# Mamba and FFN on eight cores: first tile rearranged, row norms by pairs of chunks, dt over four partition groups

### What does this kernel compute?

```python
normed = _layer_norm(x, ln_gamma, ln_beta)            # x: (8, 4096, 1024)
zxbcdt = normed @ W_in + b_in                         # z 2048, xs 2048, B 64, C 64, dt 8
dt = softplus(dt_part + dt_bias);  A = -exp(A_log)
decay = exp(dt * A);  dtx = dt[..., None] * xs
h = decay * h + dtx (outer) B;  y = h . C             # a scan over 4096 steps, 8 heads
out = ((y + D_skip * xs) * silu(z)) @ W_out + b_out
x = _layernorm(x + (x + out))
x = _layernorm(x + gelu((x @ U1) @ V1 + b1) @ U2 @ V2 + b2)
```

### What was edited?

- Start: seven of nineteen constant loads move behind the first seven weight loads (one of them goes away); VectorE waits for constants only where it first uses them; the rows of tile 0 are loaded into `r` itself, which serves both the first norm and the residual, and its features by ScalarE's queue; VectorE scales and shifts four of eight feature blocks of tile 0, GpSimd the other four.
- Weight parts: the load of part i+1 is issued ahead of the work on part i; the second pair of rows of tile 1 is loaded behind part 11 and no longer behind part 5.
- Norms: `ln_rows` normalises two chunks at a time, with three Newton steps for the inverse square root where there were four. The second pair of the middle norm stands behind `steps` of the next tile.
- dt: the eight matmuls write four partition groups, two matmuls each; VectorE adds the four.
- The third x product stands ahead of the next tile's broadcast.

```diff
     def sync_program(e):
         for dst, src in (
             (ident[:], dident.ap()), (ones[:], dones.ap()), (gam[:], dgam.ap()), (bet[:], dbet.ap()),
-            (wdt[:], dwdt.ap()), (wbc[:], dwbc.ap()), (bz[:], dbz.ap()), (bBs[:], dbB.ap()),
-            (bCs[0:64], dbC.ap()), (bCs[64:128], dbC.ap()), (bdt[:], dbdt.ap()), (dtb[:], ddtb.ap()),
-            (Acol[:], dalog.ap()), (Dbc[:], AP(ddsk, 0, [[0, 128], [1, 8]])), (mask[:], dmask.ap()),
-            (bxb[:], AP(dbx, 0, [[0, 128], [1, 2048]])), (bob[:], AP(dbo, 0, [[0, 128], [1, 1024]])),
-            (b2b[:], AP(db2, 0, [[0, 128], [1, 1024]])), (b1[:], db1.ap()),
+            (wdt[:], dwdt.ap()), (wbc[:], dwbc.ap()), (bdt[:], dbdt.ap()), (dtb[:], ddtb.ap()),
+            (Acol[:], dalog.ap()), (bBs[:], dbB.ap()), (bCs[64:128], dbC.ap()), (bz[:], dbz.ap()),
         ):
             e.dma_start(out=dst, in_=src).then_inc(d_res, 16)
         for n, ((tensor, place), _, _) in enumerate(stream):
             if n == n_first:
                 for i in range(2):
                     e.wait_ge(d_ts[i], 16 * 12)
+            if n == RING:
+                for dst, src in (
+                    (mask[:], dmask.ap()), (Dbc[:], AP(ddsk, 0, [[0, 128], [1, 8]])),
+                    (bxb[:], AP(dbx, 0, [[0, 128], [1, 2048]])), (bob[:], AP(dbo, 0, [[0, 128], [1, 1024]])),
+                    (b2b[:], AP(db2, 0, [[0, 128], [1, 1024]])), (b1[:], db1.ap()),
+                ):
+                    e.dma_start(out=dst, in_=src).then_inc(d_late, 16)
...
             for k in range(8):
-                mm = e.matmul(ps(6, pn=8), wdt[:, k, :], uT[j % 2][:, k, :], start=(k == 0), stop=(k == 7))
+                mm = e.matmul(ps(6, p0=32 * (k % 4), pn=8), wdt[:, k, :], uT[j % 2][:, k, :], start=(k < 4), stop=(k >= 4))
...
             x_product(j, 0, 1)
             ffn_out(j - 1)
             x_product(j, 0, 2)
+            x_product(j, 0, 3)
             if j + 1 < NT:
                 ln_broadcast(j + 1)
-            for n in first[2:] + rest:
+            for n in first[3:] + rest:
...
             e.tensor_scalar(rs[:, cs].bitcast(I32), nv[:, cs].bitcast(I32), -0.5, float(0x5F3759DF), ALU.mult, ALU.add)
             e.tensor_scalar_mul(nv[:, cs], nv[:, cs], -0.5)
             e.drain()
-            for _ in range(4):
+            for _ in range(3):
...
-        def moments(c, src):
-
+        def ln_rows(c, done):
+
+            e.drain()
             for i in range(2):
-                e.bn_stats(bst[:, c, i, :], src[:, i * 512:(i + 1) * 512])
-            e.drain()
-            e.bn_aggr(mv[:, c, :], bst[:, c, :, :].rearrange("p a b -> p (a b)"))
-            rsqrt(slice(c, c + 1))
-
-        def normalise(c, done):
-            e.drain()
-            e.tensor_scalar(r[:, c, :], r[:, c, :], mv[:, c, 0:1], rs[:, c:c + 1],
-                            ALU.subtract, ALU.mult).then_inc(done, 1)
+                for h in range(2):
+                    e.bn_stats(bst[:, c + i, h, :], r[:, c + i, h * 512:(h + 1) * 512])
+            e.drain()
+            for i in range(2):
+                e.bn_aggr(mv[:, c + i, :], bst[:, c + i, :, :].rearrange("p a b -> p (a b)"))
+            rsqrt(slice(c, c + 2))
+            for i in range(c, c + 2):
+                e.tensor_scalar(r[:, i, :], r[:, i, :], mv[:, i, 0:1], rs[:, i:i + 1],
+                                ALU.subtract, ALU.mult).then_inc(done, 1)
...
         def ln1(j):
             for c in range(NC):
-                e.wait_ge(d_xst[c % 2], 16 * (2 * j + c // 2 + 1))
+                if j:
+                    e.wait_ge(d_xst[c % 2], 16 * (2 * (j - 1) + c // 2 + 1))
+                    rows = xst[c % 2][:]
+                else:
+                    e.wait_ge(d_row[c], 16)
+                    rows = r[:, c, :]
                 for i in range(2):
-                    st = e.bn_stats(bst[:, c, i, :], xst[c % 2][:, i * 512:(i + 1) * 512])
-                st.then_inc(v_st, 1)
+                    st = e.bn_stats(bst[:, c, i, :], rows[:, i * 512:(i + 1) * 512])
+                if j:
+                    st.then_inc(v_st, 1)
             e.drain()
...
             e.drain()
+            if j == 0:
+                e.wait_ge(d_res, 16 * n_res)
...
@@ -643,6 +656,9 @@
             e.drain()
             e.tensor_scalar(dtx, ps(6, pn=8), bdt[:], None, ALU.add)
             e.drain()
+            for g in range(1, 4):
+                e.tensor_tensor(dtx, ps(6, p0=32 * g, pn=8), dtx, ALU.add)
+                e.drain()
             e.scalar_tensor_tensor(dtn, dtx, -1.0, dtx, ALU.mult, ALU.min).then_inc(v_na, 1)
...
             e.drain().then_inc(v_qt, 1)

         ln1(0)
+        e.tensor_add(bdt[:], bdt[:], dtb[:])
+        e.wait_ge(s_pro, 1)
+        e.tensor_scalar_mul(Acol[:], Acol[:], -1.0)
+        e.wait_ge(s_rm, 1)
+        e.wait_ge(d_xf0, 16)
+        for f in range(4, 8):
+            e.tensor_tensor(uT[0][:, f, :], uT[0][:, f, :], Rb, ALU.mult)
+            e.drain()
+            e.tensor_tensor(uT[0][:, f, :], uT[0][:, f, :], Mb, ALU.add).then_inc(v_u, 1)
         steps(0)
...
         for c in range(NC):
             o_out(0, 3, c)
-            ln_row(c, v_x1)
+            if c == 1:
+                ln_rows(0, v_x1)
         for j in range(1, NT):
             steps(j)
+            ln_rows(2, v_x1)
             z_add(j, 0, 5)
...
@@ -889,14 +914,12 @@
             x_sum(j, 0, 1)
             ffn_sum(j - 1, 0)
             ffn_sum(j - 1, 1)
-            ln_row(0, v_out)
             ffn_sum(j - 1, 2)
-            ln_row(1, v_out)
+            ln_rows(0, v_out)
             ffn_sum(j - 1, 3)
             x_sum(j, 0, 2)
-            ln_row(2, v_out)
+            ln_rows(2, v_out)
             x_sum(j, 0, 3)
-            ln_row(3, v_out)
             x_sum(j, 0, 4)
...
             o_sum(j, 3, 6)
-            ln_row(0, v_x1)
+            ln_rows(0, v_x1)
             o_sum(j, 3, 7)
-            for c in range(1, NC):
-                ln_row(c, v_x1)
         j = NT - 1
+        ln_rows(2, v_x1)
         x1_copies(j)
         q_copies(j)
         ffn_sum(j, 0)
         ffn_sum(j, 1)
-        ln_row(0, v_out)
+        ln_rows(0, v_out)
         ffn_sum(j, 2)
-        ln_row(1, v_out)
         ffn_sum(j, 3)
-        ln_row(2, v_out)
-        ln_row(3, v_out)
+        ln_rows(2, v_out)
...
         def affine(j):
-            for f in range(8):
-                e.wait_ge(g_u, 8 * j + f + 1)
+            for f in ((4, 0, 5, 6, 1, 7, 2, 3) if j == 0 else range(8)):
+                if j == 0 and f >= 4:
+                    e.wait_ge(v_u, f - 3)
+                else:
+                    e.wait_ge(g_u, max(8 * j - 4, 0) + f + 1)
                 e.activation(uT[j % 2][:, f, :], uT[j % 2][:, f, :], AF.Identity, scale=gam[:, f:f + 1],
                              bias=bet[:, f:f + 1]).then_inc(s_uT, 1)
...
+        e.dma_start(out=uT[0][:], in_=AP(dxf, 0, [[SEQ, 128], [128 * SEQ, 8], [1, T]])).then_inc(d_xf0, 16)
...
         def scaled(j):
             e.wait_ge(s_rm, j + 1)
-            e.wait_ge(d_xf, 16 * (j + 1))
+            if j:
+                e.wait_ge(d_xf, 16 * j)
+            else:
+                e.wait_ge(d_xf0, 16)
             u = uT[j % 2]
-            for f in range(8):
+            for f in range(8 if j else 4):
                 e.tensor_tensor(u[:, f, :], u[:, f, :], Rb, ALU.mult)
             e.drain()
-            for f in range(8):
+            for f in range(8 if j else 4):
                 e.tensor_tensor(u[:, f, :], u[:, f, :], Mb, ALU.add).then_inc(g_u, 1)
...
         def combine(i):

             t = tw[i % 2]
+            if 1 <= i < 23:
+                load_part(i + 1)
             e.wait_ge(d_tl[i % 2], 16 * (i // 2 + 1))
             e.tensor_tensor(t[:, 0], t[:, 1], t[:, 0], ALU.subtract)
             e.tensor_tensor(t[:, 1], t[:, 3], t[:, 1], ALU.subtract)
@@ -1157,8 +1190,6 @@
             e.tensor_tensor(t[:, 2], t[:, 2], t[:, 3], ALU.subtract).then_inc(g_tw, 1)
             e.wait_ge(g_tw, i + 1)
             e.dma_start(out=parts(i)[1], in_=t).then_inc(d_ts[i % 2], 16)
-            if i + 1 < 24 and i:
-                load_part(i + 1)
...
-        for c in range(2):
-            load_rows(0, c)
-        load_features(0)
-        for c in range(2, 4):
-            load_rows(0, c)
+        for c in range(NC):
+            e.dma_start(out=r[:, c, :], in_=AP(dx, c * 128 * D, [[D, 128], [1, D]])).then_inc(d_row[c], 16)
         scaled(0)
         load_part(0)
         load_part(1)
@@ -1208,17 +1235,16 @@
         weighted_b(0, 0)
         spread(0, 1)
         load_features(1)
-        load_residual(0)
         load_rows(1, 0)
         load_rows(1, 1)
         weighted_b(0, 1)
         for i in range(0, 6):
             combine(i)
-        load_rows(1, 2)
-        load_rows(1, 3)
         spread(0, 2)
         for i in range(6, 12):
             combine(i)
+        load_rows(1, 2)
+        load_rows(1, 3)
         weighted_b(0, 2)
         for i in range(12, 18):
             combine(i)
```

(33 more changed lines are left out.)

### Where does the old version spend its time?

How to read it: one execution, slowest core, us unless ns; L and a number is a source line. 1 busy time by engine, 2 the same in 40 slices (tenths; PEclk the granted TensorE clock), 3 DMA queues, 4 the chain that set the end, 5 groups by cost and what they waited for, 6 DMA issues and landing times.

```text
span 4282.2 us, 38072 instructions; the slowest of 8 cores (4266.8 to 4282.2 us)
## 1 busy us (share of the span) xinstructions
PE 3984.3 (93%) x12320; PEld 2156.8 (50%) x12320; DVE 1666.8 (39%) x3381; ACT 578.0 (13%) x786; POOL 634.4 (15%) x705
## 2 busy tenths in 40 slices
PE   3996599999999999999999999999999999999977
PEld 1442254555546554465545555455554655456533
DVE  1230361644525443533516336154443444243322
ACT  1100011010210102120120202101021010201011
POOL 2334530200102001100102001020010200100000
PEclk8998799999999999999999999999999999999988
DMA  4564442443334433433334433244333443243321
GB/s 127 182 210 169 136 167 84 158 146 119 123 108 149 146 108 118 152 128 133 99 118 160 141 129 127 87 158 144 118 123 117 149 145 110 74 163 131 130 69 49
DMA packets 152559, 557.26 MB, mean 130 GB/s; under 512 B 16752, under 2 KB 17136, under 8 KB 152240
## 3 DMA queue, kind: packets, MB, share of 16 engines
q1 hardware_dynamic: 116784, 420.47, 30.1%
q0 software_dynamic: 35584, 134.36, 9.2%
HBM read 512.69 MB, written 42.07 MB: 130 GB/s over the span
## 4 chain that ended last, share of the span: by engine, by line
PE 82%; DVE 7%; DMA 4%; DVEq 3%; issue 2%; POOL 1%; ACT 1%; POOLq 1%; SPq 0%; ACTq 0%
PE PS L357 15%; PE PS L314 15%; PE PS L330 14%; PE PS L420 10%; PE PS L411 10%; PE PS L399 3%; DMA S<-wst 2%; PE PS L471 2%; PE PS L507 2%; PE PS L450 2%; PE PS L437 1%; PE PS L481 1%; PE PS L280 1%; PE PS L489 1%; PE PS L473 1%
## 5 line engine op out<-in xcount | busy, mean ns | idle before, releaser
L411 PE MATMUL PS<-PT,ring 128*128 128x512 f32 x1024 | 480.5, 593 | 7.6 <-ACT PT L1040 7.6
L420 PE MATMUL PS<-Hs,ring 128*128 128x512 f32 x1024 | 480.5, 593 | 4.3 <-ACT Hs L1046 4.3
L314 PE MATMUL PS<-uT,ring 128*128 128x256 f32 x1792 | 406.9, 383 | 5.7 <-DVE xs L776 5.7
L788 DVE TENSOR_TENSOR r<-PS,r 128x1024 f32<-128x1024 f32 x196 | 240.0, 1225 | 419.6 <-PE PS L357 418.3
L357 PE MATMUL PS<-ring,sz 128*128 128x512 f32 x896 | 401.4, 597 | 0.0
L330 PE MATMUL PS<-ring,uT 128*128 128x512 f32 x896 | 392.5, 592 | 0.0
L314 PEld LDWEIGHTS PS<-uT,ring 128*128 128x128 f32 x1792 | 342.8, 192 | 67.3 <-issue 21.2
L314 PE MATMUL PS<-S,ring 128*128 128x256 f32 x1344 | 314.2, 392 | 46.9 <-ACT sz L1001 46.4
L411 PEld LDWEIGHTS PS<-PT,ring 128*128 128x128 f32 x1024 | 193.9, 190 | 255.0 <-issue 255.0
L420 PEld LDWEIGHTS PS<-Hs,ring 128*128 128x128 f32 x1024 | 193.9, 190 | 251.8 <-issue 251.8
L314 PEld LDWEIGHTS PS<-S,ring 128*128 128x128 f32 x1344 | 264.8, 198 | 88.1 <-issue 49.8
(11 more groups left out here) (131 smaller groups left out, 4094.4 us busy)
## 6 DMA issues: line engine op xcount, KB each, us to landing
ring<-wst SPq DMA_DIRECT2D x460, 512.0 KB, 3.7
ring<-wt SPq DMA_DIRECT2D x336, 512.0 KB, 3.7
S<-wst POOLq DMA_DIRECT2D x24, 1024.0 KB, 8.2
wt<-S POOLq DMA_DIRECT2D x24, 1024.0 KB, 5.4
xst<-x POOLq DMA_DIRECT2D x32, 512.0 KB, 8.7
uT<-xf POOLq DMA_DIRECT2D x8, 2048.0 KB, 12.0
abc<-scr POOLq DMA_DIRECT2D x32, 512.0 KB, 4.8
r<-x POOLq DMA_DIRECT2D x8, 2048.0 KB, 11.4
```

What stands on the lines that cost most here:

```text
L314: mm = e.matmul(ps(bank, 256, i * 256), w[:, k * 256 + i * 128:k * 256 + (i + 1) * 128], operand(n, uT[j % 2], su, k, 4), start=(n in (1, ...
L411: mm = e.matmul(ps(m % 4), w1[m // 4][:, o:o + 128], PT[:, k, :], start=(k == 0), stop=(k == 1))
L420: mm = e.matmul(ps(6 + mt), w2[m // 4][:, o:o + 128], Hs[m % 2][:], start=(m == 0), stop=(m == 31))
L788: e.tensor_tensor(dst, p, dst, ALU.add).then_inc(v_op, 1)
```

### How long did it take before?

| What | Value |
|---|---|
| Profiled execution, its own time | 4283.71 us |
| Span of the slowest core (all: 4266.8 to 4282.2 us) | 4282.2 us |
| TensorE matmuls, busy | 3984.3 us (93%) |
| VectorE, busy | 1666.8 us (39%) |
| ScalarE and GpSimd, busy | 578.0 us (13%) and 634.4 us (15%) |
| Granted TensorE clock, mean of the slowest core | 0.972 of full speed |
| Shares of the chain that ended last | TensorE 82%, VectorE 7%, DMA 4% |
| Load of one weight part, from issue to landing | 8.2 us |
| Store of one weight part, from issue to landing | 5.4 us |
| First dt matmul starts | 78.07 us |
| First dt matmul of tile 1 starts | 559.74 us |

### Did it help?

The kernel now needs 3.2% less time.

The changed kernel takes 0.9681 of the time of the kernel before (95% interval 0.9656 to 0.9706), 3.2% less. Its undisturbed runs lie between 4143.88 and 4151.96 us; the median of all six is 4151.52 us.

A forecast was written before the change was run, and what follows sets the result against it. TensorE was taken to set the end almost everywhere, idling mostly for five waits that the change touches. Terms 32 + 36 + 36 + 46 + 13 + 16 = 179 us, taken as 175, gave 4109 us (4065 to 4175).

The forecast's parts named there:

- dt over four groups: Seven tile boundaries: dt's groups run side by side, dt falls from 7.0 to about 1.9 us, 36 us in all.
- The reading that foretold it: State update, halves in different column groups: busy 8.7 us for 64 passes, about half the one-after-another time at dt's rate.
- The dt steps ahead of two norms: Boundaries: with two norms behind the dt chain, ScalarE's first evictions come early enough to remove 46.4 us of waits.
- The stretch behind the FFN: The x product ahead of the broadcast covers most of the broadcast's 15.6 us wait, saving 13 us.
- Tile 0 behind its start: Tile 0's 85.5 us stall, ending when GpSimd has combined eighteen weight parts, shrinks; 36 us taken after the late rows.
- 2.7 us less per part, some 45 in all: GpSimd's weight parts in tile 0: a load issued one part ahead waits only for the previous part's store.
- The late rows: Tile 1's rows load behind the twelfth part; VectorE and the next broadcast wait, so 36 us is taken, not 45.
- The start: Rows and features load first, VectorE takes half the features; first broadcast near 30 us, not 51.8; dt 32 us earlier.
- The ends: Last tile's norms by pairs, 23.5 us of wait, lose 8; final output norms as much; 16 us together.

### Why was the prediction right in direction and too large?

The kernel became 3.2% faster, and the main cause is the boundary between tiles: from dt's first matmul to the FFN's first transpose TensorE spends 246.5 us in seven boundaries in place of 344.3, 97.9 of the 131.8 us between the two profiles. The prediction forecast 175 us less, at 4109 us, with a range (4065 to 4175) that holds the 4143.88 to 4151.96 us measured. That it holds them is in part luck: two terms were wrong by 51 and 21 us, and gains that were not counted, 16 us at the boundaries and 12 us in tiles 1 to 6, made up for part of that. Term by term:

- **dt over four groups, forecast 36 us at the boundaries: right.** The 16 passes took 1.9 us in place of 7.0. With dt in one group again and the three adds away, each boundary took 40.3 us in place of 35.2, so 5.1 us times seven, 36 us, came back in full. The reading that foretold it was rough: the state update, with two column halves, was said to be busy about half of what one after another would take; its 8.7 us are 62% of the 14.0 us of 64 passes at half of dt's 7.0 over 16. The Trainium skill, TensorEngine Tiling (Array Packing), section Theoretical Speedup, gives up to 4 times for a small dimension of 32 or less; here it was 7.0 over 1.9, 3.7 times.

- **The dt steps ahead of two norms, forecast 46 us: the right mechanism, too small a size.** With the second pair of the middle norm put back ahead of dt, the wait for ScalarE's first evictions returned (5.6 us a tile) and the three boundaries that could be read grew by 7.8 us each; six of them make 47. Without dt's 36 us the boundaries gave 62 us. Of these, 46.4 are the waits, as forecast, and 14.5 are slower passes, which the sum put at nothing: behind each wait the next 32 passes of TensorE took 8.52 to 9.86 us in place of 7.07, at a granted clock of 0.50 (1.2 GHz). By parts of the change, 47 of the 62 go with the place behind dt, and the other 15 are left to the shorter norms, by pairs and with three Newton steps; no run took these alone.

- **The stretch behind the FFN, forecast 13 us saved by the third x product ahead of the broadcast: the step that failed.** The broadcast's wait of 15.6 us went as forecast. But the sum put at nothing what the output norms, which now finish sooner, release on GpSimd, and the seven stretches from the FFN's output product to the scan grew from 420.3 to 458.4 us. The output rows are stored sooner, and GpSimd's scaling of the next tile's features, which stands behind those stores, starts 24.1 us behind the output products in place of 36.1. It now meets VectorE ahead of the fifth x sum (VectorE's adding up of the fifth x product): in tile 6 a copy of two columns took 10.28 us while GpSimd multiplied. TensorE waited for this sum, 48.7 us in six tiles, and was slower behind each wait (9.75 us for 16 passes in place of 7.03 in tile 6). With that scaling held until the fifth x sum, the copy took 0.16 us, the wait was gone, the stretches took 394.8 us and the kernel 4093.67 us. So the collision costs 64 us on the slowest core and 44 to 56 us on the other seven, and the new order by itself saves 25 us there (420.3 less 394.8). That it is the norms that let GpSimd start sooner is read from the traces (the last store of the rows is issued 16.4 us behind the output products in place of 27.7); no run put the norms or the x product back alone.

- **Tile 0 behind its start, forecast 36 us: 15.3.** GpSimd's chain of weight parts does set this tile: with three of four subtractions left out, dt of tile 1 came 57 to 58 us earlier. But the step "2.7 us less per part, some 45 in all" is wrong. With each load behind the store again, dt of tile 1 came at 498 to 510 us against 510 to 525, so the load ahead gained nothing and seems to cost some 9 us. The estimate counted the wait for the store, but not the pause of 2.44 us inside the subtractions where an issue stands directly ahead of them (0.31 before), nor the second part's wait for the first one's store, which spreads their stores to 19.6 us from 8.7. Where the 15.3 us come from, no run shows.

- **The late rows, taken to cost tile 0 some of its gain: wrong.** With the rows loaded behind part 5 again, the 73.1 us wait at the broadcast became one of 81.2 us in the fourth x group, and dt of tile 1 came at 519 to 526 us, no earlier. The wait was slack of GpSimd's chain, read at another place.

- **The start, forecast 32 us: 26.9.** The first dt matmul starts at 51.1 us in place of 78.1; the first broadcast went out at 31.1 us, as forecast near 30. What fell short lies behind it: VectorE's products and sums, 0.69 us alone, took 1.59 to 1.75 us beside GpSimd's, and GpSimd's took 1.57 to 1.69 us each (6.28 and 6.77 us for four) where they take 1.23 (9.81 for eight). No run took one of the start's changes alone.

- **The ends, forecast 16 us: 18.1** (9.1 up to the end of the last output product and 9.0 behind it).

- **Tiles 1 to 6 behind their first scan matmul, not forecast: 11.7 us.** Before the change GpSimd's scaling met VectorE later, and TensorE waited for it in tiles 1 to 3, 5.7 us in all and with slower passes behind.

Without the collision the change would have gone past its forecast: the 4093.67 us with the scaling held are 190 under the 4283.93 of before.

### What carries over to other kernels?

When a change lets one engine finish sooner, follow what its result releases on the engines off the path, and see which instruction of the critical engine's suppliers the released work will meet. Price a stall of TensorE at more than its length: behind the six waits that went, the passes at the lower clock had cost 14.5 us on top of 46.4. Ask of a long wait which chain feeds it before pricing what stands next to it: a run that only moved a stall (73.1 to 81.2 us) and one that shortened the chain (57 to 58 us) told the two apart. Small matmuls of eight output rows are worth spreading over partition groups when TensorE is the limit and the adds fall on an engine with time to spare.

### What was not expected of the hardware?

- VectorE's copy of 128x2 elements took 10.28 us while GpSimd ran eight products of 128x512 (9.81 us), and 0.16 us with that run moved away. The Trainium skill, SBUF — State Buffer, section Who interferes with whom, says that copies and operations with one scalar may need a port pair shared with GpSimd, and that the one that issues second is blocked. The trace agrees with 10.28 us against 0.16, and goes further in one point: the copy outlasted the whole run of eight products and not a single one of 1.23 us (9.81 over 8). Which of the two came first the trace leaves open: the copy's record starts at 3202.07 us, and the run's at 3202.50, right behind an issue of GpSimd from 3201.73 to 3202.49. Nor does every meeting end so: with the scaling held, the run started at 3163.27 us, while VectorE was at its mask steps, and these took 1.28 to 1.38 us each in place of 0.28 to 0.35.
- GpSimd paused 2.44 us (and 2.07 in the second part with loads behind the stores) ahead of the third subtraction when it had issued a transfer directly ahead of the first, and 0.31 us when that issue lay a wait of 7 us or more back. So a transfer issued by GpSimd can cost it more than its 0.75 us of issue; what it does in the pause is not shown.
- Sixteen passes of dt over four partition groups took 1.9 us, each still 593 ns long in the records: up to four at a time. The next matmuls started as the last of them ended (1011.45 and 1011.38 us at tile 2), so no cost of the switch is visible.
- Behind a wait of 7.69 us TensorE's granted clock was 0.50 (1.2 GHz) and its next 32 passes took 8.52 us in place of 7.07; behind one of 10.44 us, again at 0.50, 16 longer passes took 9.75 us in place of 7.03. A wait of the engine that sets the end thus cost 1.5 to 2.7 us more than its length in these rows.
